# Turning the intermediate rows of half of the expert tiles on TensorE instead of with DMA transposes

### What does this kernel compute?

```python
logits = (x @ wt.T + repeat(g @ wg.T, s)) / 2
topk_w, topk_idx = top_k(softmax(logits), 2)          # weights normalized to sum 1
gp = leaky(einsum('th,ehm->etm', x, w_gate))
up = einsum('th,ehm->etm', x, w_up)
y_all = einsum('etm,emh->eth', gp * up, w_down)
y = sum over the two chosen experts of y_all * topk_w
p = leaky(x @ sw_gate) * (x @ sw_up) @ sw_down        # shared expert
out = x + y + p
```

### Which lines change?

For b = 1 and b = 3 VectorE scales the intermediate rows in place, TensorE turns them in f32 (two 128 x 128 transposes against the identity) into the first half of `ps_y[b]`, the PSUM bank that the tile's own down product will fill, and ScalarE and VectorE split them from there into `hts`. The transposes of tile i - 1 stand in TensorE's order behind gate/up of tile i and ahead of down of tile i - 3. SyncE issues no DMA transpose for these tiles. For b = 0 and b = 2 the path stays; their `hrow` buffer is now chosen by b // 2. The wait for `p_ok` ahead of the first use of the `ps_y` banks moves one tile earlier.

```diff
--- before.py
+++ after.py
@@ -77,6 +77,13 @@
         WIDE = EARLY
         AHEAD = U - 1
         STATIC = 3
+
+        def on_pe(b):
+            return b % 2 == 1
+
+        def pe_turned(j, b):
+            return j * 2 + (b + 1) // 2
+
         assert U == KH
         YW = 2 * TPG
         YB = 4
@@ -239,6 +246,7 @@
                                                          sem("eg_ok"), sem("elg_ok"), sem("eh_ok"))
         hsq_ok, hexp_ok, hscale_ok, hinv_ok, yscale_ok = (sem("hsq_ok"), sem("hexp_ok"), sem("hscale_ok"),
                                                           sem("hinv_ok"), sem("yscale_ok"))
+        hs_ok, eh_tr = sem("hs_ok"), sem("eh_tr")
         ehhi_ok, ehlo_ok, ey_mm, ey_ok, y_out = (sem("ehhi_ok"), sem("ehlo_ok"), sem("ey_mm"),
                                                  sem("ey_ok"), sems("y_out", U))
         tiles_ok = sem("tiles_ok")
@@ -340,7 +348,7 @@
             def turn_h(i, b):
                 sp.wait_ge(ehlo_ok, i + 1)
                 sp.sem_inc(h_go, 1)
-                sp.dma_start_transpose(hts[:, b, :, :], hrow[:, b % 2, :, :].rearrange("p s m -> p (s m)")).then_inc(hts_in[b], 16)
+                sp.dma_start_transpose(hts[:, b, :, :], hrow[:, b // 2, :, :].rearrange("p s m -> p (s m)")).then_inc(hts_in[b], 16)
 
             def load_piece(k):
                 if k:
@@ -355,7 +363,8 @@
                         store_y(i - AHEAD, (b - AHEAD) % U)
                     if not last:
                         turn_x(i + AHEAD, (b + AHEAD) % U, static and i + AHEAD < U)
-                    turn_h(i, b)
+                    if not on_pe(b):
+                        turn_h(i, b)
                     if static and U <= i < U + 2 * KH and i % 2 == 0:
                         load_piece((i - U) // 2)
 
@@ -606,11 +615,15 @@
                 act.wait_ge(eh_ok, i + 1)
                 A(ge[:, b % 2, :], he[:, b % 2, :], ACT.Square, accum_out=h_sq[:, b:b + 1]).then_inc(hsq_ok, 1)
 
+            def h_high_pe(i, b, turned):
+                act.wait_ge(eh_tr, turned)
+                A(hts[:, b, 0:KM, :].rearrange("p k t -> p (k t)"), ps_y[b][:, 0:M], C).then_inc(ehhi_ok, 1)
+
             def h_high_e(i, b, turned=None):
                 act.wait_ge(hscale_ok, i + 1)
                 if turned is not None:
-                    act.wait_ge(hts_in[(b - 2) % U], turned)
-                A(hrow[:, b % 2, 0, :], he[:, b % 2, :], C, scale=h_scale[:, b:b + 1]).then_inc(ehhi_ok, 1)
+                    act.wait_ge(hts_in[b], turned)
+                A(hrow[:, b // 2, 0, :], he[:, b % 2, :], C, scale=h_scale[:, b:b + 1]).then_inc(ehhi_ok, 1)
 
             def y_rows(i, b, stored=None):
                 act.wait_ge(ey_mm, i + 1)
@@ -626,14 +639,16 @@
                     if not last:
                         x_high_e(i + AHEAD, (b + AHEAD) % U, j * 32 + 16 * ((b + AHEAD) // 2 + 1),
                                  j * 16 + 16 * ((b + AHEAD - 2) // U + 1))
+                    if b and on_pe(b - 1):
+                        h_high_pe(i - 1, b - 1, pe_turned(j, b - 1))
+                    elif not b and not (static and j == 0):
+                        h_high_pe(i - 1, U - 1, pe_turned(j, 0))
                     h_square(i, b)
                     if b >= AHEAD:
                         y_rows(i - AHEAD, b - AHEAD, None if static and j == 0 else j * 16)
                     elif not (static and j == 0):
                         y_rows(i - AHEAD, b - AHEAD + U, None if static and j == 1 else j * 16 - 16)
-                    if b >= 2:
-                        h_high_e(i, b, j * 16 + 16)
-                    else:
+                    if not on_pe(b):
                         h_high_e(i, b, None if static and j == 0 else j * 16)
                     if static and U <= i < U + 2 * KH and i % 2:
                         k = (i - U) // 2
@@ -653,7 +668,8 @@
             shared_gate(EARLY * KS, 0)
             for i in (TILES - 2, TILES - 1):
                 y_rows(i, i % U, 16 * (i // U))
-                act.wait_ge(hts_in[i % U], 16 * (i // U + 1))
+            for b in (0, 2):
+                act.wait_ge(hts_in[b], 16 * TURNS)
             h_high(EARLY * KS, 0, ht_late)
             for m in range(1, KS):
                 shared_gate(EARLY * KS + m, m % 2)
@@ -917,6 +933,11 @@
             tile_scales(0)
             dve.wait_ge(tiles_ok, 1)
 
+            def h_low_pe(i, b):
+                dve.wait_ge(ehhi_ok, i + 1)
+                V.tensor_tensor(hts[:, b, KM:2 * KM, :].rearrange("p k t -> p (k t)"), ps_y[b][:, 0:M],
+                                hts[:, b, 0:KM, :].rearrange("p k t -> p (k t)"), ALU.subtract).then_inc(ehlo_ok, 1)
+
             def expert_h(i, b, first, last=False):
                 g, h = ge[:, b % 2, :], he[:, b % 2, :]
                 dve.wait_ge(eg_ok, i + 1)
@@ -928,6 +949,8 @@
                                        ).then_inc(eh_ok, 1)
                 if not last:
                     x_low_e(i + AHEAD, (b + AHEAD) % U)
+                if on_pe((b - 1) % U) and not (first and b == 0):
+                    h_low_pe(i - 1, (b - 1) % U)
 
                 c = slice(b, b + 1)
                 dve.wait_ge(hsq_ok, i + 1)
@@ -940,8 +963,11 @@
                 dve.wait_ge(hinv_ok, i + 1)
                 V.tensor_tensor(y_scale[:, c], h_inv[:, c], inv_dn[:, bass.ds(i, 1)], ALU.mult).then_inc(yscale_ok, 1)
                 dve.wait_ge(hscale_ok, i + 1)
+                if on_pe(b):
+                    V.tensor_scalar(h, h, h_scale[:, c], None, ALU.mult).then_inc(hs_ok, 1)
+                    return
                 dve.wait_ge(ehhi_ok, i + 1)
-                V.scalar_tensor_tensor(hrow[:, b % 2, 1, :], h, h_scale[:, c], hrow[:, b % 2, 0, :], ALU.mult, ALU.subtract
+                V.scalar_tensor_tensor(hrow[:, b // 2, 1, :], h, h_scale[:, c], hrow[:, b // 2, 0, :], ALU.mult, ALU.subtract
                                        ).then_inc(ehlo_ok, 1)
 
             x_low_e(2, 2)
@@ -1115,8 +1141,19 @@
                             n += 1
                 last.then_inc(eg_mm, 1)
 
+            def h_tr(i, b, scaled, first):
+                pe.wait_ge(hs_ok, scaled)
+                if not first:
+                    pe.wait_ge(ey_ok, i - (U - 1))
+                for m in range(KM):
+                    last = nc.tensor.transpose(ps_y[b][:, m * P:(m + 1) * P], he[:, b % 2, m * P:(m + 1) * P], ident)
+                last.then_inc(eh_tr, 1)
+
             def expert_down(i, b, turned, first, e):
-                pe.wait_ge(hts_in[b], turned)
+                if on_pe(b):
+                    pe.wait_ge(ehlo_ok, i + 1)
+                else:
+                    pe.wait_ge(hts_in[b], turned)
                 pe.wait_ge(yscale_ok, i + 1)
                 if not first:
                     pe.wait_ge(ey_ok, i - (U - 1))
@@ -1140,8 +1177,12 @@
                 for b in range(LAST if last else U):
                     i = j * U + b
                     expert_gate_up(i, b, j * 16 + 16, static and i < U, expert(i))
-                    if static and i == AHEAD:
+                    if static and i == 2:
                         pe.wait_ge(p_ok, EARLY * TPG)
+                    if b and on_pe(b - 1):
+                        h_tr(i - 1, b - 1, pe_turned(j, b - 1), static and j == 0)
+                    elif not b and not (static and j == 0):
+                        h_tr(i - 1, U - 1, pe_turned(j, 0), static and j == 1)
                     if b >= AHEAD:
                         expert_down(i - AHEAD, b - AHEAD, j * 16 + 16, static and i < U + AHEAD, expert(i - AHEAD))
                     elif not (static and i < AHEAD):
```

### Where does the old version spend its time?

How to read it: one execution, slowest core, us unless ns; L and a number is a source line. 1 busy time by engine, 2 the same in 40 slices (tenths; PEclk the granted TensorE clock), 3 DMA queues, 4 the chain that set the end, 5 groups by cost and what they waited for, 6 DMA issues and landing times.

```text
span 645.0 us, 10849 instructions
## 1 busy us (share of the span) xinstructions
PE 585.1 (91%) x2594; PEld 281.4 (44%) x2595; DVE 427.5 (66%) x949; ACT 313.5 (49%) x589; POOL 180.8 (28%) x261
## 2 busy tenths in 40 slices
PE   6999978898487879999898999999999999999997
PEld 1234635536133324434343443444444646464645
DVE  2588999777774555656565665666634868686845
ACT  3636423878364556666565666666642222222220
POOL 0000102103232122222222222223105858575410
PEclk9999988898699998999999999999999999999999
DMA  8972306375499789999999999999957696968451
GB/s 293 387 282 71 98 1 223 106 260 161 90 189 200 192 179 226 218 225 225 199 222 203 232 226 218 218 210 233 214 132 260 205 316 197 307 212 293 136 191 65
DMA packets 164774, 130.83 MB, mean 203 GB/s; under 512 B 119248, under 2 KB 127440, under 8 KB 164752
## 3 DMA queue, kind: packets, MB, share of 16 engines
q1 hardware_dynamic: 153952, 95.16, 59.7%
q0 software_dynamic: 10800, 35.40, 20.3%
HBM read 75.60 MB, written 27.00 MB: 159 GB/s over the span
## 4 chain that ended last, share of the span: by engine, by line
PE 34%; DMA 23%; DVE 19%; ACT 7%; issue 6%; SPq 5%; POOL 3%; DVEq 0%; ACTq 0%; POOLq 0%
PE bank L1114 15%; DMA htx<-xb 7%; PE bank L1052 7%; PE bank L1128 6%; PE bank L1069 4%; DMA xb<-xb 3%; DMA htx<-in_xT 3%; POOL wexp L473 3%; DMA wexp<-in_xT 2%; DVE wexp L701 2%; PE bank L1031 2%; ACT wexp L522 2%; DMA area<-in_x 2%; ACT area L619 1%; DMA out_dram<-area 1%
## 5 line engine op out<-in xcount | busy, mean ns | idle before, releaser
L1114 PE MATMUL bank<-wexp,xb 128*128 x432 | 101.0, 385 | 19.6 <-issue 9.1
L1114 PE MATMUL bank<-wexp,htx 128*128 x420 | 97.9, 383 | 13.3 <-DMA htx<-xb 13.0
L1052 PE MATMUL bank<-htx,swgu 128*128 128x512 f16 x480 | 104.6, 379 | 0.0
L1128 PE MATMUL bank<-wexp,area 128*128 x426 | 103.2, 379 | 0.4 <-issue 0.4
L427 POOL DMA_INDIRECT area<-in_x,idx_e x71 | 69.5, 978 | 35.7 <-issue 31.9
L1114 PEld LDWEIGHTS bank<-wexp,xb 128*128 128x128 f16 x432 | 40.5, 99 | 77.7 <-issue 34.5
L473 POOL DMA_INDIRECT wexp<-slot_rows,idx_c x64 | 69.6, 1088 | 15.5 <-issue 11.6
L1052 PEld LDWEIGHTS bank<-htx,swgu 128*128 128x128 f16 x480 | 46.6, 98 | 56.7 <-issue 0.5
L1052 PE MATMUL bank<-xb,swgu 128*128 128x512 f16 x288 | 65.2, 386 | 5.5 <-DVE gs_t L860 5.1
L1114 PEld LDWEIGHTS bank<-wexp,htx 128*128 128x128 f16 x420 | 39.5, 99 | 69.3 <-issue 26.7
L575 ACT ACTIVATE xb<-area,scale 128x512 f16<-128x512 f32 x71 | 50.9, 716 | 35.6 <-DMA htx<-xb 19.0
(11 more groups left out here) (148 smaller groups left out, 674.0 us busy)
## 6 DMA issues: line engine op xcount, KB each, us to landing
slot_rows<-area SPq DMA_DIRECT2D x71, 256.0 KB, 2.5
htx<-in_xT SPq DMA_DIRECT2D x6, 1024.0 KB, 7.5
area<-in_x SPq DMA_DIRECT2D x20, 256.0 KB, 5.9
out_dram<-area SPq DMA_DIRECT2D x20, 256.0 KB, 4.6
wexp<-in_xT SPq DMA_DIRECT2D x4, 1024.0 KB, 14.5
acc<-in_xT SPq DMA_DIRECT2D x3, 1024.0 KB, 9.2
area<-in_w_gate SPq DMA_DIRECT2D x6, 512.0 KB, 4.8
area<-in_w_up SPq DMA_DIRECT2D x6, 512.0 KB, 5.9
```

The costliest lines, as they stand in the source:

```text
L1052: last = mm(ps[b][:, :], swgu[:, which, wp, k, m * P:(m + 1) * P], xhl[:, xp, k, :], start=n == 0, stop=n == 3 * KH - 1)
L1114: last = mm(ps_gu[b][:, :], xts[b][:, xp * KH + k, :], w, start=n == 0, stop=n == 3 * KH - 1)
L1128: last = mm(ps_y[b][:, :], hts[:, b, hp * KM + m, :], w, start=n == 0, stop=n == 3 * KM - 1)
```

### How long did it take before?

| | before |
|---|---|
| median of 3 runs | 652.17 us |
| the profiled execution, its own time | 646.79 us |
| its span | 645.0 us |
| PE busy | 585.1 us (91%) |
| DVE busy | 427.5 us (66%) |
| ACT busy | 313.5 us (49%) |
| POOL busy | 180.8 us (28%) |
| chain that ended last, by engine | PE 34%, DMA 23%, DVE 19%, ACT 7% |

### What happened to the run time?

The kernel now needs 2.2% more time.

| | before | after |
|---|---|---|
| median of 6 runs | 650.16 us (645.92 to 653.43) | 663.59 us (661.37 to 669.64) |
| ratio to before, 95% interval | | 1.022 (1.016 to 1.028) |
| the profiled execution, its own time | 646.79 us | 663.40 us |
| its span | 645.0 us | 661.6 us |
| chain that ended last | PE 34%, DMA 23% | PE 50%, DMA 12% |

The first row holds all six runs of either kernel; the three of the table further up are among those of before. The span is 16.6 us longer. The last gate/up of the expert stage starts at 472.97 us before and at 490.44 us after; the first starts at 169.92 and 169.41 us. The loss is made in the expert stage, which takes 303.05 us from its first gate/up to its last before and 321.03 us after.

A forecast was written before the change was run, and what follows sets the result against it. The prediction took TensorE to set the expert stage's pace while waiting for DMA transposes of x. It summed 652 - 22 + 16 = 646 us, range 634 to 659.

The forecast's parts named there:

- 16 us on: TensorE, expert stage: two added f32 transposes for each of 35 tiles, 0.2 to 0.25 us each, 0.45 us per turned tile.
- 22 us off: Expert stage, 35 of 71 intermediate DMA transposes gone: 16 us of steady loss and 6 us in the early tiles regained.
- some 0.7 us more: VectorE, per turned tile: extra work inside a period it fills by 60%.
- The way to the other side: Waits come from gather, cast, transpose latency: about 6 us back, 16 us paid, 662 us; slower by over 1% given 0.24.

### Why was the prediction wrong?

The main cause. The kernel became 2.2% slower (650.2 to 663.6 us) because TensorE's instruction sequencer now waits for VectorE's scaled intermediate rows once for every two tiles, in the middle of its program, and does its register reads (the expert numbers) for the next down and the next gate/up only behind that wait. That closes a loop of 9.05 us on average for two tiles, where the array has 7.98 us of work. Three kernels show it, each with the two transposes of every second tile still in TensorE's stream: with the wait away (constants turned instead) 642.8 us; with the wait met early, by putting the transposes behind the down product, 640.1 us; with the wait in place but the register reads moved ahead of it, 641.6 us. All three are faster than the kernel before, and two tiles take them 8.33 to 8.34 us on average. The idle time showed as 17.6 us of "issue" in the expert stage.

Point by point ("turned" means transposed; x is the gathered token tile, still turned by DMA):

- The prediction said that in the expert stage TensorE sets the pace and that what it waits for is a DMA. That was right for the kernel before. Its waits for turned x, 21.7 us from 170 to 480 us, fell to 1.4 us after the change, but mainly because the new loop was slower than the DMAs: in the three kernels without the loop they were back at 6.0 to 15.5 us.
- The step that failed: the prediction took the wait for the scaled rows as free, because they "should be ready about 0.5 us before TensorE reaches their transposes". From 250 us on the half microsecond was right (the transposes start 0.43 to 0.72 us after the scaling ends, with no gap ahead of them). But the lead that counts is the sequencer's: from the end of the scaling to the next down matmul it needs 1.0 to 1.35 us, and from there to the next gate/up 1.65 to 2.2 us, where 1.29 us is the undisturbed distance. The sum had no term for it. By comparison with the kernels without the effect that term is 21 to 24 us (663.6 less 642.8, 641.6 and 640.1). Early in the stage, ahead of 250 us, the array itself waited for the scaled rows, 7.2 us in five waits; with the register reads moved ahead it still did, 6.5 us in five waits, so this is not what made the kernel slow.
- The prediction put 16 us on for the two f32 transposes of each of 35 tiles. That was too much. One follows the other after 0.11 us, both take 0.22 us of the array, where 0.45 us was assumed. And even these 7.7 us in all do not show in the time: the kernel with them and without the wait (642.8 us) is as fast, within the scatter of the runs, as the one with neither (642.5 us). The waits for turned x are 15.5 us in the first and 20.4 us in the second, so most of the work seems to fill time in which TensorE waits for x anyway. The Trainium skill, TensorE: Matmul & The Clock Gate, section Part 4: PE-mode transpose, gives some 275 ns for one 128 x 128 bf16 transpose in a kernel; the f32 records here last 273 ns, and as with the matmuls that is longer than the distance to the next.
- The prediction took 22 us off for the removed DMA transposes. That was too much: it is as much as all the waits for turned x in the trace of the kernel before (21.7 us). With half of the DMA transposes of intermediate rows gone and nothing put on TensorE the time was 642.5 us, 8.1 us off, and the waits for turned x were still 20.4 us from 170 to 480 us. That the sixteen engines were full (share 1.10 to 1.13) did not mean that a sixth less of transposed bytes frees TensorE from them; in a 220 us stretch of that kernel the share was still 0.99.
- A smaller size was off without effect: VectorE was to get some 0.7 us more for a turned tile. By its records it gets about 0.3 us more (0.35 for the scaling and 0.42 for the split, in place of 0.48).
- The two errors nearly cancel, which is luck: -22 + 16 = -6 us was predicted, and without the loop 8 to 10 us off were measured, inside the range. The result is outside the range because of the loop alone.
- The way to the other side was named with 662 us, close to what was measured, but for another reason: only about 6 us come back, as the waits come from the latency of the chain of gather, cast and transpose, and the transposes on TensorE are paid in full. The first half came near (8.1 us came back); whether latency is the reason was not tested. The second half was wrong, as the transposes cost almost nothing. That the total fits is luck.

What stays open: why TensorE still waits about as long for turned x after half of the transposes of intermediate rows are gone. From issue to landing an x transpose into htx took a median of 5.6 us before and 5.2 us then (250 to 470 us). The cause was not tried.

### What carries over to other kernels?

When work that waits for another engine is put into the middle of TensorE's stream, ask when the sequencer comes to the wait, not when the array comes to the work: what stands behind it in program order (register reads, address arithmetic) starts only when the wait ends. Put such work behind other queued matmuls, or do the register reads ahead of the wait; here either was worth over 3% (663.6 to 640.1 or 641.6 us). Then walk the path from the wait through the engines back to the same wait, and compare that length with the work of the same stretch. The sign of it in the profile is idle time ahead of matmuls that is put down to "issue", while the waits for other engines went down.

### What did the runs show of the hardware?

- The read of an expert number from SBUF into a register of TensorE's sequencer took 0.30 us at best and 1.11 us at most in the kernel after; with the operations around it, 1.0 us and more passes from the end of the wait for the scaled rows to the next down matmul (1.30 us at 375.46). The reads of one kernel differ in length (0.30 us at 375.68, 0.90 us at 377.26); why was not tried.

```profile
L1170 PEldq TENSOR_LOAD <-tile_exp x142: 297/312/1107, 168.4 to 498.7; - x142
```

- With one such read and a row of address operations for each gate/up and each down, TensorE's sequencer has little lead at some places: in the kernel before its first address of a gate/up was formed at 340.10 us for a matmul that started at 340.41.
- Two f32 transposes of 128 x 128 take 0.22 us of the array. All such records of the kernel after from 250 to 480 us (ns, minimum, median, maximum):

```profile
L1149 PE MATMUL bank<-cst,htx x50: 272/273/273, 258.4 to 475.6; 128*128 128x128 f32 x50
```
